# One attention and MoE kernel: three places in other PSUM banks, y ahead of the deviation, four buffers of h, spare rows one block per round

### What does this kernel compute?

```python
h = layernorm(patches(x) @ W.T + b) * gamma + beta        # 128 batches x 124 tokens, 256 wide
n = layernorm(h)
q, k, v = n @ Wq.T + bq, n @ Wk.T + bk, n @ Wv.T + bv
h = h + softmax(q @ k.T / scale) @ v                      # within each batch of 124 tokens
n = layernorm(h)
p = softmax(relu(n @ router_w1 + router_b1) @ router_w2 + router_b2)   # 6 experts
top_w, top_i = top_k(p, 2); g = softmax(top_w)
h = h + sum over the two of g * (relu(relu(n @ w1[e] + b1[e]) @ w2[e] + b2[e]) @ w3[e] + b3[e])
```

### What does the change do?

- The logits are written to bank 0 instead of bank 5, the places to bank 3 instead of bank 4, and what each product waits for follows from that.
- On VectorE, y (which needs the mean only), h and the second statistics come straight after the first statistics, ahead of the gates and the place; y waits for each mean and no longer for rstd1, h waits for rstd1. The first part of the top two (up to `max`) is a function of its own, `probabilities`, and comes ahead of nmr L996.
- h has four buffers instead of three (KEPT).
- GpSimd sends scatters 0 to 3 of a group behind rstd3 and 4 to 5 behind rstd1; before it was 0 to 2 and 3 to 5.
- SyncE writes the 2 + 5 blocks of spare rows one per round from round 5 on, at the round's end; before, all seven at the start of round 5.

```diff
+KEPT = 4
...
-        h = sb("h", [P, RING, GB, D])
+        h = sb("h", [P, KEPT, GB, D])
...
-            def spare_rows():
-
-                for i in range(2):
+            def spare_rows(i):
+
+                if i < 2:
                     sp.dma_start(out[NTOK + i * TILE:NTOK + (i + 1) * TILE, :].rearrange("(p j) n -> p j n", p=P),
                                  pad_rows[:, :, 0:D]).then_inc(S["dummy_cleared"], 16)
-                for i in range(SPARE):
-                    at = NE * REGION + i * TILE
+                else:
+                    at = NE * REGION + (i - 2) * TILE
                     src = pad_rows[:] if i % 2 == 0 else xg[:, 0, :, :]
                     sp.dma_start(rows_dram[at:at + TILE, :].rearrange("(p j) n -> p (j n)", p=P),
                                  src.rearrange("p j n -> p (j n)")).then_inc(S["dummy_cleared"], 16)
...
 
             def step(it, group_of):
                 slot_it, rnd_it = slot_of(it, group_of)
-                if it == DEPTH:
-                    spare_rows()
...
-                                 h[0:TOK, slot, :, :]).then_inc(h2_stored[slot], 16)
+                                 h[0:TOK, g % KEPT, :, :]).then_inc(h2_stored[g % KEPT], 16)
+                if DEPTH <= it < DEPTH + 2 + SPARE:
+                    spare_rows(it - DEPTH)
...
-                    scatter(x5[0], range(3, 6))
+                    scatter(x5[0], range(4, 6))
...
-                    scatter(g, range(3 if g < G - 1 else GB * TOPK))
+                    scatter(g, range(4 if g < G - 1 else GB * TOPK))
...
-                    bank_read(pe, (S["topk"], it - 4, (it - 4) * TOPK_N + 1), (S["probs_ready"], it - 3, (it - 3) * GB + GB))
+                    bank_read(pe, (S["rh_sb"], it - 4, it - 3), (S["probs_ready"], it - 3, (it - 3) * GB + GB))
...
-                    bank_read(pe, (S["q_sb"], it - 2, (it - 2) * 2 + 1))
+                    bank_read(pe, (S["topk"], it - 4, (it - 4) * TOPK_N + 1), (S["q_sb"], it - 2, (it - 2) * 2 + 1))
...
-                    bank_read(pe, (S["xn2T_sb"], it - 3, (it - 3) * 2 + 2), (S["pT_sb"], it - 3, it - 2),
-                              (S["pos"], it - 5, (it - 5) * POS_N + 1))
+                    bank_read(pe, (S["xn2T_sb"], it - 3, (it - 3) * 2 + 1), (S["pos"], it - 5, (it - 5) * POS_N + 1))
                     W = GB * E8
-                    pe.matmul(banks[4][0:TOK, 0:W], before[0:TOK, 0:TOK], picked[0:TOK, :], start=True, stop=False,
+                    pe.matmul(banks[3][0:TOK, 0:W], before[0:TOK, 0:TOK], picked[0:TOK, :], start=True, stop=False,
                               skip_group_check=True)
...
-                    bank_read(pe, (S["pos"], it - 4, (it - 4) * POS_N + 1), (S["xn2T_sb"], it - 3, (it - 3) * 2 + 2),
-                              (S["pT_sb"], it - 3, it - 2))
+                    bank_read(pe, (S["xn2T_sb"], it - 3, (it - 3) * 2 + 2), (S["pT_sb"], it - 3, it - 2))
...
+                    bank_read(pe, (S["q_sb"], it - 1, (it - 1) * 2 + 1), (S["topk"], it - 4, (it - 4) * TOPK_N + 1))
                     for j in range(GB):
-                        mm = pe.matmul(banks[5][0:TOK, j * E8:j * E8 + NE], rhT[:, j * TOK:(j + 1) * TOK], rw2_sb[:],
+                        mm = pe.matmul(banks[0][0:TOK, j * E8:j * E8 + NE], rhT[:, j * TOK:(j + 1) * TOK], rw2_sb[:],
...
+                if x4:
+                    probabilities(*x4)
...
+                if x0:
+                    g, slot, rnd = x0
+                    at = g * LN1_N
+                    for j in range(GB):
+                        v.wait_ge(S["ln1"], at + GB + 1 + j)
+                        v.scalar_tensor_tensor(out=y[R, j, :], in0=embedded(j), scalar=mv[R, 0, j, 0:1],
+                                               in1=gamma_bc[R, :], op0=ALU.subtract, op1=ALU.mult).then_inc(S["ln1"], 1)
+                    wait(v, h2_stored[g % KEPT], g // KEPT * 16)
+                    wait(v, S["xn2_ready"], (g - KEPT + 1) * GB)
+                    v.wait_ge(S["rstd1"], g * 2 + 2)
+                    for j in range(GB):
+                        v.wait_ge(S["ln1"], at + 2 * GB + 1 + j)
+                        v.scalar_tensor_tensor(out=h[R, g % KEPT, j, :], in0=y[R, j, :], scalar=rstd[R, 0, j:j + 1],
+                                               in1=beta_bc[R, :], op0=ALU.mult, op1=ALU.add).then_inc(S["ln1"], 1)
+                if x0:
+                    g, slot, rnd = x0
+                    statistics(1, lambda j: h[R, g % KEPT, j, :], S["ln1"], g * LN1_N + 4 * GB, g)
                 if x4:
                     gates(*x4)
...
-                if x0:
-                    g, slot, rnd = x0
-                    at = g * LN1_N
-                    v.wait_ge(S["rstd1"], g * 2 + 2)
-                    for j in range(GB):
-                        v.scalar_tensor_tensor(out=y[R, j, :], in0=embedded(j), scalar=mv[R, 0, j, 0:1],
-                                               in1=gamma_bc[R, :], op0=ALU.subtract, op1=ALU.mult).then_inc(S["ln1"], 1)
-                    wait(v, h2_stored[slot], rnd * 16)
-                    wait(v, S["xn2_ready"], (g - RING + 1) * GB)
-                    for j in range(GB):
-                        v.wait_ge(S["ln1"], at + 2 * GB + 1 + j)
-                        v.scalar_tensor_tensor(out=h[R, slot, j, :], in0=y[R, j, :], scalar=rstd[R, 0, j:j + 1],
-                                               in1=beta_bc[R, :], op0=ALU.mult, op1=ALU.add).then_inc(S["ln1"], 1)
-                if x0:
-                    g, slot, rnd = x0
-                    statistics(1, lambda j: h[R, slot, j, :], S["ln1"], g * LN1_N + 4 * GB, g)
...
-                v.tensor_tensor(logits[R, :, 0:NE], banks[5][R, 0:GB * E8].rearrange("p (b e) -> p b e", e=E8)[:, :, 0:NE],
+                v.tensor_tensor(logits[R, :, 0:NE], banks[0][R, 0:GB * E8].rearrange("p (b e) -> p b e", e=E8)[:, :, 0:NE],
...
-            def top_two(g, slot, rnd):
+            def probabilities(g, slot, rnd):
...
                 wait_apart(v, s, at + 6, S["dve_passed"])
                 for j in range(GB):
                     v.max(mx[R, j, :], pn[R, j, :]).then_inc(s, 1)
+
+            def top_two(g, slot, rnd):
+
+                s = S["topk"]
+                at = g * TOPK_N
...
```

More of the change, by code:

```diff
@@ L207, in audio_tower @@
         x_loaded = [sem(f"x_loaded{i}") for i in range(RING)]
-        h2_stored = [sem(f"h2_stored{i}") for i in range(RING)]
+        h2_stored = [sem(f"h2_stored{i}") for i in range(KEPT)]
         scattered = [sem(f"scattered{i}") for i in range(SENT)]
@@ L508, in step @@
                     wait_apart(pool, S["xn2_ready"], (g + 1) * GB, S["pool_passed"])
-                    scatter(g, range(3 if g < G - 1 else GB * TOPK))
+                    scatter(g, range(4 if g < G - 1 else GB * TOPK))
             pipeline(step)
-            for i in range(RING):
-                pool.wait_ge(h2_stored[i], 16 * uses(i, RING))
+            for i in range(KEPT):
+                pool.wait_ge(h2_stored[i], 16 * uses(i, KEPT))
             pool.wait_ge(S["dummy_cleared"], 16 * (2 + SPARE))
@@ L619, in step @@
                         if c == 0:
-                            bank_read(pe, (S["xn2T_sb"], it - 4, (it - 4) * 2 + 1))
+                            bank_read(pe, (S["pos"], it - 5, (it - 5) * POS_N + 1), (S["xn2T_sb"], it - 4, (it - 4) * 2 + 1))
                         else:
-                            bank_read(pe, (S["pT_sb"], it - 3, it - 2), (S["pos"], it - 5, (it - 5) * POS_N + 1),
-                                      (S["xn2T_sb"], it - 4, (it - 4) * 2 + 2))
+                            bank_read(pe, (S["pT_sb"], it - 3, it - 2), (S["xn2T_sb"], it - 4, (it - 4) * 2 + 2))
                         for j in range(GB):
@@ L644, in step @@
                     pe.wait_ge(S["topk"], g * TOPK_N + 18)
-                    bank_read(pe, (S["xn2T_sb"], it - 3, (it - 3) * 2 + 2), (S["pT_sb"], it - 3, it - 2),
-                              (S["pos"], it - 5, (it - 5) * POS_N + 1))
+                    bank_read(pe, (S["xn2T_sb"], it - 3, (it - 3) * 2 + 1), (S["pos"], it - 5, (it - 5) * POS_N + 1))
                     W = GB * E8
-                    pe.matmul(banks[4][0:TOK, 0:W], before[0:TOK, 0:TOK], picked[0:TOK, :], start=True, stop=False,
+                    pe.matmul(banks[3][0:TOK, 0:W], before[0:TOK, 0:TOK], picked[0:TOK, :], start=True, stop=False,
                               skip_group_check=True)
                     for k in range(1, GB):
-                        pe.matmul(banks[4][0:TOK, k * E8:W], ones[0:TOK, 0:TOK], picked[0:TOK, 0:W - k * E8],
+                        pe.matmul(banks[3][0:TOK, k * E8:W], ones[0:TOK, 0:TOK], picked[0:TOK, 0:W - k * E8],
                                   start=False, stop=False, skip_group_check=True)
                     for k in range(GB):
-                        mm = pe.matmul(banks[4][0:TOK, W:W + E8], ones[0:TOK, 0:TOK], picked[0:TOK, k * E8:(k + 1) * E8],
```

(15 more changed lines are left out.)

### What did one profiled run look like?

How to read it: one execution, slowest core, us unless ns; L and a number is a source line. 1 busy time by engine, 2 the same in 40 slices (tenths; PEclk the granted TensorE clock), 3 DMA queues, 4 the chain that set the end, 5 groups by cost and what they waited for, 6 DMA issues and landing times.

```text
span 1378.9 us, 28362 instructions
## 1 busy us (share of the span) xinstructions
PE 1246.0 (90%) x7888; PEld 1086.9 (79%) x7888; DVE 1057.9 (77%) x3590; ACT 840.9 (61%) x1838; POOL 927.0 (67%) x740
## 2 busy tenths in 40 slices
PE   3897899999999999999727999999999999999994
PEld 3786787888788878887616888888888888888884
DVE  3586888888888888888554677777777787778773
ACT  1474665676667666766514666666666666666672
POOL 2126577777777777777781587766777676767766
PEclk8899999999999999999957999999999999999997
DMA  2026344444444444444765888666966678778655
GB/s 81 26 65 187 99 116 105 113 122 113 109 111 120 114 108 114 120 113 106 207 168 166 213 181 172 111 117 125 222 110 121 121 131 198 126 144 203 109 73 61
DMA packets 134563, 176.49 MB, mean 128 GB/s; under 512 B 38019, under 2 KB 102406, under 8 KB 134406
## 3 DMA queue, kind: packets, MB, share of 16 engines
q0 software_dynamic: 75456, 69.19, 31.4%
q1 hardware_dynamic: 56822, 101.44, 24.2%
q10 hardware_dynamic: 2128, 4.05, 1.1%
HBM read 168.72 MB, written 101.48 MB: 196 GB/s over the span
## 4 chain that ended last, share of the span: by engine, by line
PE 45%; DVE 18%; POOL 15%; issue 8%; DMA 3%; SPq 3%; ACT 0%; POOLq 0%; DVEq 0%; ACTq 0%
PE bank L726 25%; PE bank L750 13%; POOL expert_rows L480 7%; POOL rstd L468 6%; PE bank L716 4%; DVE h L1088 3%; DVE h L1051 3%; DVE y L1045 3%; DVE xn1T_lo L1007 2%; PE bank L545 1%; DVE stats L952 1%; POOL vareps L465 1%; DVE mxi L1126 1%; DVE negmax L1001 1%; DMA x_in<-in_x 1%
## 5 line engine op out<-in xcount | busy, mean ns | idle before, releaser
L532 POOL DMA_INDIRECT out<-yo,tail x268 | 437.5, 1632 | 200.3 <-issue 149.7
L480 POOL DMA_INDIRECT expert_rows<-rec,row_i x256 | 348.3, 1360 | 79.3 <-issue 63.5
L910 ACT ACTIVATE h2v<-bank,small 128x512 f32<-128x512 f32 x134 | 92.5, 690 | 207.5 <-PE bank L726 193.8
L750 PE MATMUL bank<-w_sb,h_hi 128*128 128x256 f32 x1072 | 210.1, 289 | 2.0 <-issue 2.0
L726 PE MATMUL bank<-x_hi,w_sb 128*128 128x512 f32 x536 | 178.6, 394 | 5.1 <-DVE x_lo L1222 2.6
L726 PE MATMUL bank<-h_hi,w_sb 128*128 128x512 f32 x536 | 177.1, 391 | 1.7 <-DVE h_lo L1222 1.2
L750 PEld LDWEIGHTS bank<-w_sb,h_hi 128*128 128x128 f32 x1072 | 172.4, 192 | 2.7 <-issue 2.4
L750 PE MATMUL bank<-w_sb,h_lo 128*128 128x256 f32 x536 | 152.1, 284 | 0.0
L869 ACT ACTIVATE xn<-h,nmr,rstd 124x256 f32<-124x256 f32 x128 | 66.5, 590 | 118.9 <-DVE nmr L1080 118.9
L465 POOL TENSOR_SCALAR vareps<-mv 124x4 f32<-124x4 f32 x96 | 22.4, 234 | 159.4 <-DVE mv L955 115.6
L726 PEld LDWEIGHTS bank<-x_hi,w_sb 128*128 128x128 f32 x536 | 101.7, 190 | 28.9 <-issue 6.2
(11 more groups left out here) (187 smaller groups left out, 3123.1 us busy)
## 6 DMA issues: line engine op xcount, KB each, us to landing
w_sb<-split_weights SPq DMA_DIRECT2D x201, 512.0 KB
xg<-expert_rows SPq DMA_DIRECT2D x67, 530.0 KB
out<-h SPq DMA_DIRECT2D x32, 496.0 KB
small<-in_esmall SPq DMA_DIRECT2D x69, 134.0 KB
split_weights<-half_w SPq DMA_DIRECT2D x36, 256.0 KB
x_in<-in_x SPq DMA_DIRECT2D x32, 250.0 KB
raw_w<-in_eweights SPq DMA_DIRECT2D x36, 128.0 KB
out<-yo,tail POOLq DMA_INDIRECT x268
```

Source lines behind the costliest of these rows:

```text
L480: pool.indirect_dma_start(rows_dram, bass.IndirectOffsetOnAxis(ap=row_i[0:TOK, slot, j, k:k + 1], axis=0), rec[0:TOK, slot, j, :], None).t ...
L532: pool.indirect_dma_start(out, bass.IndirectOffsetOnAxis(ap=tail[:, s, j, E8:].bitcast(I32), axis=0), yo[:, ys, j, :], None, compute_op=AL ...
L750: mm = pe.matmul(banks[6 + b][:, (j % 2) * D:(j % 2 + 1) * D], act[:, c, j * P:(j + 1) * P], w[:, 2, c, wh, :], start=(c == 0 and p == 0), ...
L910: act.activation(h2v[:, m, :], banks[4 + m][:], ACT.Relu, bias=small[:, slot, DC + m:DC + m + 1]).then_inc(S["h2_v"], 1)
```

### How fast was the old version?

| | before |
|---|---|
| time, median of 3 runs | 1379.26 us (1377.37 to 1383.24) |
| profiled execution: its own time / its span | 1380.74 us / 1378.9 us |
| mean granted clock of TensorE | 0.962 |
| busy over the span: PE / DVE / ACT / POOL | 1246.0 / 1057.9 / 840.9 / 927.0 us |
| busy in 50 to 650 us: PE / DVE / ACT / POOL | 553.79 / 503.99 / 391.91 / 417.26 us of 600 |
| busy in 720 to 1379 us: PE / DVE / ACT / POOL | 625.16 / 488.91 / 412.30 / 445.83 us of 659 |
| PE's share of the chain that ended last, whole span | 45% (DVE 18%, POOL 15%, issue 8%) |

### Did it help?

Run time went down by 2.7%.

| | before | after |
|---|---|---|
| time, median | 1380.49 us (1377.37 to 1383.24, 4 runs) | 1344.01 us (1342.78 to 1346.98, 4 runs) |
| ratio after / before, 95% interval | | 0.9729 (0.971 to 0.9748) |
| profiled execution's span | 1378.9 us | 1341.0 us |
| a full round of the first stage | 19.68 us | 19.10 us |
| first transposes of the second stage begin | 729.05 us | 691.00 us |

The kernel is 36.5 us faster, twice what was forecast. The second stage takes the same time in both traces (1378.9 - 729.05 = 649.9 us, 1341.0 - 691.00 = 650.0 us), so the whole difference lies in the first.

A forecast was written before the change was run, and what follows sets the result against it. The prediction took a ring of VectorE and GpSimd, each waiting for the other, to set the 19.68 us round. From 1379 us it took 10 for the rounds and 8 for the spare rows: 1361 us, range 1346 to 1371 us.

The forecast's parts named there:

- a ring of VectorE and GpSimd: In first-stage rounds, VectorE and GpSimd wait for each other and set the round: 19.68 us, to become about 19.3 us.
- taking y (1.66 us) from between rstd1 and h: On VectorE in each round: y no longer stands between rstd1 and h, which takes 1.66 us out of the ring.
- the gates in front of the first nmr: Gates and place, about 1.35 us, now between second statistics and nmr; 0.61 us was a wait before, so 0.74 us is added.
- a fourth scatter behind rstd3: GpSimd sends four scatters after rstd3, not three; that way grows from 6.35 to about 6.86 us, 0.51 us more.
- the burst of spare rows: Seven blocks sent at once held up one x_in load for 9.4 us; one per round should give back 8 to 9 us.
- "10 us" for the rounds: First stage: 0.3 to 0.4 us saved in each of 27 full rounds, about 10 us.
- the thin rounds: Rounds of the first stage other than the 27 full ones: expected to save less than 0.3 to 0.4 us each.
- the floor: GpSimd's own work in a round, about 18.7 us with its gaps, taken as the least a round could take.
- TensorE's waits fall away, but it isn't what holds the ring: TensorE's waits for logits and place vanish in the rounds, but TensorE, busy about 18.2 us of each, does not hold the ring.
- rstd1 beside y may stretch by 0.8 us: Slower case: y stretches rstd1 or scatters 0.8 us a round, ring loses 12 us, spare rows delay loads: 1383 us; slower 0.04.

### Why the prediction missed

**What was right.** The prediction said that a ring of VectorE and GpSimd sets the round of 19.68 us, that taking y (1.66 us) from between rstd1 and h shortens it, that the gates in front of the first nmr and a fourth scatter behind rstd3 give part of it back, and that the burst of spare rows costs a wait of 9.4 us. All of this was there. The main cause of the 36.5 us is y's new place, ahead of the wait for rstd1, GpSimd's first rstd: with that wait alone put back in front of y, and all else as in the kernel after, the round went from 19.10 to 20.49 us and the time from 1344.0 to 1388.7 us, above the kernel before (1382.7 us beside it). The second cause is the spare rows: spread over seven rounds in the kernel before and nothing else, they gave 9.4 us (1372.65 beside 1382.02 us), and the round that had taken 30.07 us took 19.68.

**The step that failed: "10 us" for the rounds.** The forecast was 1361 us, and 1346 us at the least. It took 0.3 to 0.4 us off each of 27 full rounds, "and less in the thin rounds". The mechanism was right, but this term was mis-sized: up to round 5 and from round 7 on the traces lost 26.8 us. Three things were missing:

- The full round lost 0.58 us. By the same instructions in both traces, taking y out gave 1.44 us (1.66 in the prediction), the gates and the place cost 0.68 (0.74) and the fourth scatter behind rstd3 cost 0.20 (0.51). The fourth scatter is the largest error: the way from the end of rstd3, GpSimd's third, to the next group's vareps (the short instruction ahead of each rstd) went from 6.37 to 6.57 us (315.70 to 322.27) and not to 6.86, as behind the last scatter of four the next vareps starts at once, and the prediction had charged a gap of 0.3 us. Over rounds 7 to 30 the 0.58 us make 13.9 us, where 0.3 to 0.4 us make 7 to 10.
- The rounds at both ends gave 6.2 us up to round 5 and 3.4 us from round 31 on. The prediction had "less" for them and put no number to it. The fill has fewer scatters, but the way rstd1, y, h is there in full: round 2 went from 18.85 to 16.99 us. With y behind rstd1 again the gain of the fill was lost (round 5 reached at 126.1 us; 125.1 before, 118.9 after), but that of the end was not (rounds 31 to 35 took 72.8 us; 76.7 before, 73.3 after), so the end's doesn't come from y. With the moved banks alone the end gained 2.1 us.
- Five rounds of before took 20 to 21 us, 3.8 us more in sum than five of 19.68 (in after the like came to 0.5 us), and were taken for 19.68 us like the others.

The burst of spare rows was put at 8 to 9 us and gave 10.4 us when spread alone (30.07 to 19.68 us for its round): the round had been stretched by more than the 9.4 us of the wait. The 18.7 us of GpSimd's own work, which the prediction called the floor, isn't one either: with h and the second statistics behind the gates the round took 18.5 us.

**"TensorE's waits fall away, but it isn't what holds the ring": half right.** With the banks moved alone the full round went from 19.68 to 19.59 us, so the 0.81 us that TensorE waited for logits and place were indeed idle time off the path. But the time went down by 6.6 us (ratio 0.9952, 0.9933 to 0.997), where the sum had nothing; by the trace it came from the rounds at the end, fewer stretched rounds and a shorter wait for the load (round 6 took 27.4 us and not 30.07), and the cause of the last two is not shown. And in the new order the move of the places is not a side matter: with them back in bank 4 TensorE waited 4.6 us in every round and the kernel took 1483 us, since VectorE now reads the places behind y, h, the second statistics and the gates. A change whose parts depend on one another can't be priced part by part on the old kernel.

**The ring terms, tested one at a time.** The prediction said that the gates, moved in front of nmr, put 0.74 us back into the ring. With h and the second statistics behind the gates again (y still early) the round fell from 19.10 to 18.5 us and the time to 1329.7 us. It said that a fourth scatter behind rstd3 adds 0.51 us. With three there the round fell to 18.8 us, the time to 1337.1 us. So these two parts of the change cost time: the gain would have been some 50 us without the first. Neither was undone together with the other.

**"rstd1 beside y may stretch by 0.8 us", the way to a slower kernel: not seen.** In the kernel after y ends 0.12 us after rstd1 has begun, so they hardly meet. With three scatters behind rstd3 rstd1 does run beside y, and took 1.05 us; in before it took 1.11 us beside the gates. The scatters kept their 1.32 us. Nor did the spread blocks of spare rows delay a load: no wait for x_in is left in after, and spread in the kernel before they left its rounds at 19.68 us.

**Not tried.** The fourth buffer of h was not taken away alone; in the trace before h waited for the store of out once, for 0.3 us. `probabilities` was not moved back alone either. Nor was y moved forward alone in the old order, so the 44.7 us are its worth in the new order.

### What carries over to other kernels?

When no engine is full and two of them wait for each other, write down the ring: every piece from one wait to the next, and whose release starts it. A start that always follows the other engine's end by the same short time (0.2 us in these traces) is such a wait, also where the profile names none. An instruction that needs only a part of what its wait covers (y needs the mean, not the deviation) is the first to take out of it; here that one wait was worth 44.7 us, more than the 36.5 us of the whole change. Sum the ring for the filling and draining rounds too, as pieces that are hidden in full rounds are missing there, and before work is moved behind a slower engine's result, look at who waits for the PSUM bank that it reads.

### What did the runs show of the hardware?

A cast on VectorE of 124x8 elements, choice, took 0.17 us (median of 32) in before and 0.71 us (median of 32) in after. In after it starts 0.57 us into one of GpSimd's scatters and ends with it:

```profile
318.25 0.71 DVE L1136 CAST choice<-mxi 124x8 f32<-124x8 uint32 x1
```

```profile
317.68 1.32 POOL L481 DMA_INDIRECT expert_rows<-rec,row_i  x1 [0.30 <-issue]
```

318.96 us is the cast's end, 319.00 us the scatter's. With three scatters behind rstd3 the pair ended at 316.58 and 316.61 us. The kernel before has the same in a round that took 20.88 us in place of 19.68, the cast now 0.59 us into the scatter:

```profile
383.44 1.32 POOL L480 DMA_INDIRECT expert_rows<-rec,row_i  x1 [0.30 <-issue]
```

```profile
384.03 0.71 DVE L1129 CAST choice<-mxi 124x8 f32<-124x8 uint32 x1
```

The max_index and tensor_tensor around it kept their times. The Trainium skill, page "SBUF — State Buffer", section "Who interferes with whom", says that a cast can run in a mode that takes the port pair which VectorE shares with GpSimd, and that whoever comes second is then blocked for the whole instruction of the first. The end of the cast agrees with it; but in before the cast started 0.23 us into a scatter (324.64 us, the scatter ran from 324.41 to 325.73 us) and took 0.17 us all the same, and another, 0.52 us into one (463.88 us), did too, so by these rows the scatter holds the cast up only in its later part. The cast in before:

```profile
324.64 0.17 DVE L1129 CAST choice<-mxi 124x8 f32<-124x8 uint32 x1
```

The same section says that a VectorE instruction with two SBUF inputs contends with a GpSimd instruction that reads SBUF. The trace agrees where VectorE's is the first: in the kernel after rstd3 takes 1.51 us (314.19 to 315.70 us), and it starts while xT_lo, with both inputs in SBUF, runs. So did all 26 rstd of the kernel before that started while xT_lo ran (1.50 to 1.51 us). Where xT_lo or half_w, which also has both inputs in SBUF, started behind the rstd (2 and 28 times in before), the rstd took 1.05 us and half_w kept its 0.41 us, so in that order neither held up the other. Beside y, whose first input is in PSUM, rstd1 takes 1.05 us. xT_lo in after, and y and rstd1 in the kernel with three scatters behind rstd3:

```profile
314.12 0.67 DVE L990 TENSOR_TENSOR xT_lo<-x_in,xT_hi 128x500 fp32r<-128x500 f32 x1
```

```profile
299.91 1.63 DVE L1028 SCALAR_TENSOR_TENSOR y<-bank,mv,gamma_bc 124x256 f32<-124x256 f32 x4
```

```profile
300.51 1.05 POOL L469 TENSOR_TENSOR rstd<-vareps,neghalf 124x4 f32<-124x4 f32 x1
```

With the places back in bank 4, where TensorE stood still for 4.6 us in every round, its mean granted clock from 200 to 580 us was 0.93; in the kernel after it was 1.00 from 50 to 620 us.
